# Window mixing on Trainium2: all of a step's statistics pieces ahead of the four residual additions

**Profile.** One profiled execution on the slowest core, in us unless ns is written; L12 is line 12 of the kernel. 1 busy time (PEld: TensorE's weight loads), 2 busy tenths in 40 slices (PEclk: granted clock), 3 DMA queues, 4 the chain that ended last, 5 costly groups with the idle time before them and its releaser, 6 DMA issues. The chain is left out here.

```text
span 2488.8 us, 66780 instructions
## 1 busy us (share of the span) xinstructions
PE 2364.8 (95%) x25485; PEld 1886.2 (76%) x25485; DVE 1992.4 (80%) x2652; ACT 1495.8 (60%) x1864; POOL 1099.0 (44%) x1477
## 2 busy tenths in 40 slices
PE   5999799999999999799999999999999889999998
PEld 5889687777787788577888888888888656666666
DVE  7887588787688786788888888888888578888775
ACT  5777576665566566566677677667767433443342
POOL 6722387787787787300000000000000068888887
PEclk9999899999999999899999999999999999999999
DMA  7874688988889889988888888888888677777774
GB/s 283 342 293 177 212 301 313 325 294 306 307 281 323 320 282 321 267 204 204 206 213 208 208 208 210 207 207 212 210 206 209 215 251 271 279 278 271 270 271 135
DMA packets 300877, 628.38 MB, mean 252 GB/s; under 512 B 50688, under 2 KB 252160, under 8 KB 291456
## 3 DMA queue, kind: packets, MB, share of 16 engines
q1 hardware_dynamic: 295616, 590.90, 77.1%
q10 hardware_dynamic: 4048, 31.11, 3.5%
q0 software_dynamic: 1008, 3.67, 0.4%
HBM read 327.81 MB, written 300.94 MB: 253 GB/s over the span
## 5 line engine op out<-in xcount | busy, mean ns | idle before, releaser
L1901 POOL TENSOR_TENSOR ql<-image,qh 128x1024 fp32r<-128x1024 f32 x128 | 305.3, 2410 | 971.4 <-ACT qh L1929 971.4
L1555 PE MATMUL c_ps<-dh,wh 128*128 128x512 f32 x1152 | 463.5, 402 | 17.5 <-DVE wl L1706 13.1
L1470 ACT ACTIVATE dh<-image 128x1632 fp32r<-128x1632 f32 x192 | 301.5, 1570 | 266.7 <-PE c_ps L1555 250.6
L1555 PE MATMUL c_ps<-dh,wl 128*128 128x512 f32 x1152 | 455.0, 395 | 0.0
L1555 PE MATMUL c_ps<-dl,wh 128*128 128x512 f32 x1152 | 453.6, 394 | 1.3 <-issue 1.3
L1664 DVE TENSOR_TENSOR dl<-image,dh 128x1632 fp32r<-128x1632 f32 x192 | 356.4, 1856 | 72.2 <-ACT dh L1470 72.2
L1125 PE MATMUL o_ps<-xh,wqh 128*128 128x512 f32 x768 | 320.8, 418 | 11.0 <-issue 7.6
L1125 PE MATMUL o_ps<-xl,wqh 128*128 128x512 f32 x768 | 304.6, 397 | 0.0
L1125 PE MATMUL o_ps<-xh,wql 128*128 128x512 f32 x768 | 303.4, 395 | 0.0
L1555 PEld LDWEIGHTS c_ps<-dh,wh 128*128 128x128 f32 x1152 | 217.7, 189 | 70.1 <-DVE wl L1706 13.2
L1555 PEld LDWEIGHTS c_ps<-dl,wh 128*128 128x128 f32 x1152 | 217.3, 189 | 53.4 <-issue 1.3
(11 more groups left out here) (210 smaller groups left out, 5024.0 us busy)
## 6 DMA issues: line engine op xcount, KB each, us to landing
qkv_scratch<-stage SPq DMA_DIRECT2D x384, 408.0 KB, 4.0
image<-qkv_scratch SPq DMA_DIRECT2D x189, 816.0 KB, 6.3
qr_scratch<-qs SPq DMA_DIRECT2D x128, 256.0 KB, 3.0
yq_scratch<-qy SPq DMA_DIRECT2D x64, 512.0 KB, 6.7
image<-qr_scratch SPq DMA_DIRECT2D x128, 256.0 KB, 6.2
image<-yq_scratch SPq DMA_DIRECT2D x128, 256.0 KB, 5.9
ox<-x_scratch SPq DMA_DIRECT2D x8, 4096.0 KB, 14.8
out<-ox SPq DMA_DIRECT2D x7, 4096.0 KB, 12.7
```

The costliest lines, as they stand in the source:

```text
L1470: act.activation(dh[kind][:, :], raw[kind], ACT.Copy).then_inc(hi_ready, 1)
L1555: last = pe.matmul(c_ps[:, m, :], w[hp][:, kind, part, o:o + P], cells[:, :, HALF * dy:HALF * dy + HALF * NB], start=(k == 0), stop=(k == 5))
L1901: pool.tensor_tensor(two_of(ql, n, tp), two(n, tp), two_of(qh, n, tp).bitcast(F32), ALU.subtract)\
```

**Old kernel.**

- time, median of 3 runs: 2491.38 us (2490.16 to 2492.57)
- profiled execution, own time: 2490.49 us
- its span, first to last instruction: 2488.8 us
- mean granted TensorE clock: 0.984
- busy: PE, PEld, DVE: 2364.8 us (95%), 1886.2 us (76%), 1992.4 us (80%)
- busy: ACT, POOL: 1495.8 us (60%), 1099.0 us (44%)
- L111 mbst, from 0 to 480 us: 144 times, 92.8 us busy, 682 ns each
- L698 image, from 0 to 480 us: 64 times, 68.7 us busy, 1076 ns each

**Computes.**

```python
x = x + _L0_conv_ref(_gn(x), w, b)     # x: 8 x 256 x 64 x 64, window mixing
x = x + _L1_conv_ref(_gn(x), ...)      # projections, 5x5 depthwise, linear attention

def _gn(v, G=32, eps=1e-05):           # group norm: mean and variance of 8 channels x 4096 points
    ...
    return ((g - m) / jnp.sqrt(s + eps)).reshape(v.shape)

def _L0_conv_ref(x, w, b):
    ...                                # pad by 4 on each side, cut into 8 x 8 windows
    y = jnp.einsum('nhjd,hij->nhid', xw, w) + b[None, :, :, None]   # 16 heads, 64 x 64 weights
    ...                                # windows back into the image, padding cut off
```

**Change tried.** All pieces of a step that are left after the chain are made before the first addition. Until now one was made behind each addition, and what was left, behind the fourth.

```diff
                 if image is not None:
                     scale()
+                for _ in pieces:
+                    pass
                 for n in range(BACKS):
                     add_back(s, n)
-                    next(pieces, None)
-                for _ in pieces:
-                    pass
```

**Predicted.** TensorE was taken to set the pace in a mixing step, its later turn-backs waiting for VectorE's additions. Six images at +2.4 us less 0.5 us given back add 11.4 us: 2503 us predicted, likely 2497 to 2508 us.

**Outcome.** Slower: a run takes 0.6% more time than it did.

The changed kernel took 2505.09 us (median of 6 runs, 2502.00 to 2507.51) against 2491.59 us (6 runs, 2488.97 to 2492.64) on the same chip. The ratio is 1.006, 95% interval 1.005 to 1.0071, which is +12.5 to +17.7 us: slower, and inside the forecast range of 2497 to 2508 us. The profiled execution took 2504.37 us, its span is 2502.4 us.

A forecast was written before the change was run, and what follows sets the result against it.

The forecast's parts named there:

- The delay of the turn-backs: Chain steps: five pieces of 0.6 us delay the first addition 3.0 us, the fourth turn-back and next mixing +2.4 us.
- The step without a chain: Other half of each image: VectorE idles 2.59 us, five pieces take 3.0 us, nearly all hide: +0 to 0.4 us.
- What the dense additions give back: Mixing's third quad loses its 0.30 us wait, group sum its 0.24 us, chain begins sooner: about 0.5 us per image.
- The sum: Six images with eight pieces in their chain step: 6 x (2.4 - 0.5) = 11.4 us added, predicting 2503 us.
- The other side: Turn-backs have unseen slack, only returns at the step's end count, 6 x 0.9 us less: 2486 us; chance of faster 0.04.
- Nothing behind the mixing absorbs it: After the mixing: the projections need all images, so nothing there can absorb the 11.4 us.

**Why the prediction was right, and which terms were off.**

The main cause of the measured +13.5 us is the five statistics pieces that now stand between the norm chain and the first residual addition in an image's first step. In a turn-back TensorE transposes a quarter of the mixing's result back to channels; the third of the four can't start until that addition has freed its PSUM banks, and TensorE waits 3.0 us there. This is so in the steps in which VectorE also makes the norm's scale and shift (the chain steps). With the pieces moved ahead in these chain steps alone, the kernel took 14.7 to 24.4 us more than before; with them moved in the other steps alone, 3.7 to 9.7 us less.

- **The delay of the turn-backs, forecast +2.4 us per image: right.** The forecast took 0.6 us for a piece, 3.0 us at the first addition and one piece less, 2.4 us, at the second. Measured from the group sum, the third turn-back starts 10.07 us later where it was 7.16 us (+2.91), and at full clock the next mixing follows it after 2.28 us where it was 2.88 (-0.60): +2.31. With two of the five pieces put behind the fourth addition, the wait was 1.80 us in place of 3.00, again 0.6 us for each piece.
- **The step without a chain, forecast 0 to +0.4 us: right, at its lower end.** VectorE had 2.59 us idle there, and five pieces take 3.0 us, but even with all eight pieces ahead it idles 0.32 us before the first addition. The idle time had grown: no piece stands behind the chain step's additions any more, so VectorE begins its pieces 4.10 us after the start of the step's mixing (180.41 - 176.31) where it was 4.80 (167.74 - 162.94).
- **What the dense additions give back, forecast 0.5 us per image: too small.** From the start of the mixing in a chain step to its group sum it was 4.92 us (4.93 in the rows shown, 147.97 to 152.90), and it became 4.15 (189.73 to 193.88): 0.77 us. With only this part of the change, an image took 27.57 us against 28.37. The forecast added up the idle times that the rows show, 0.30 us before the third quad and 0.24 before the group sum. From start to start these two stops cost more: half of the 4.15 us is 2.08, and the third quad came 2.55 us after the first (150.52 - 147.97), which is 0.47 lost, and the group sum 2.38 us after the third quad, which is 0.30 lost. That the chain begins sooner gave next to nothing more: from the group sum to the second turn of the next half's pixels it was 2.51 us and became 2.49, as the first turn's wait of 0.41 us for the bias additions went and the second turn's wait for the variance grew from 0.53 to 0.88.
- **The sum, 6 x (2.4 - 0.5) = 11.4 us: a term was missing.** At full clock an image costs 29.91 less 28.37, or 1.54 us, which is 2.31 less 0.77; six make 9.2 us. The term that the forecast did not have is TensorE's clock: in five of six images it fell from 2.4 to 1.2 GHz about the end of the 3.0 us wait, and the two turn-backs behind it took 3.2 to 3.4 us to the next mixing in place of 2.28. With 24 transposes of no use filling that wait, the clock stayed at 1.00 in all six images and the kernel took 2.7 to 9.0 us more than before, where without them it was 12.5 to 17.7. In the traces the six images grew by 14.5 us, from 171.45 to 185.98. Of these, 8.1 us are there at full clock too (179.59 us with the transposes; it is less than 9.2 because three images of the kernel before took 0.2 to 0.6 us more than 28.37). The other 6.4 us are the clock, but for about 0.6 us in the image whose clock did not fall, where VectorE waited 0.47 us for a DMA. One gain was not counted either: in the last stretch of the mixing, behind the six images, pieces are made only in two steps without a chain, and it became 1.0 us shorter (40.20 against 41.22). So the forecast of 2503 came near to 2505 partly by luck: a give-back that was sized too small and a clock loss that was not sized at all have opposite signs.
- **The other side, 2486 us if the turn-backs had slack: refuted.** They had none in the chain steps. It took a give-back of 0.9 us per image, where the forecast's own sum took 0.5; the part that gains, alone, showed 0.80. So the number is about what that part gives by itself (2483.01 us against 2488.93).
- **Nothing behind the mixing absorbs it: right.** The last group sum of the mixing came 265.01 - 250.87 = 14.1 us later, the end of the kernel 13.6 us later (spans 2502.4 and 2488.8).

What the clock does in any one execution stays partly open: behind the same 3.0 us wait it fell in five images of six in one trace and in two of six in another with the same order of work in the chain steps.

**What to carry to other kernels.**

Filler work belongs where its engine is waiting, and this differs between steps that share the same code: one step hid eight pieces in front of its additions, the other had no room for five. Ask of each step which instruction frees the buffer that the critical engine needs next, and put nothing ahead of it unless the filler's engine idles there anyway. Where it did, in the steps without a chain, moving the pieces ahead was even a gain, 0.8 us per image. In the chain step, two of the five pieces put behind the last addition made an image at full clock 1.2 us shorter (28.73 us against 29.91), which is all of their own time. When a change adds a wait of some microseconds on TensorE, count also what the clock may lose behind it.

**What the runs showed of the hardware.**

- TensorE's granted clock fell from 1.00 to 0.50 about the end of a wait of 3.0 us between dense stretches, and stood at 0.50 in the windows from 81.20 to 83.60 us. The price was about 1.0 to 1.4 us per fall: the two turn-backs took 3.2 to 3.4 us up to the next mixing instead of 2.28, and the five images with a fall took 30.91 to 31.34 us against 29.91 to 30.01 with the wait filled. The Trainium skill, "TensorE: Matmul & The Clock Gate", section "Part 1: The HAM clock gate", lists two states that the activity of the engine switches between, 1.2 and 2.4 GHz. The windows agree, with 0.50 and 1.00 and mixtures of the two where a window spans the change.
- The fall is not certain. In the mixing, by one trace of each kernel, there was none in the kernel before, whose waits there were up to 0.76 us; one in six images behind waits of 1.80 to 1.89 us; two and five in six behind waits of 3.0 us; none where transposes of no use filled the wait.
- A stop of TensorE between dense matmuls costs more than the idle time shown in front of it: 0.30 us of idle was 0.47 us from start to start, and 0.24 us was 0.30.
- bn_stats of 128 x 512 elements shows 682 ns each in a list of instructions, but eight in a row took 4.84 us, 0.6 us each: neighbours overlap in the trace, so a row of them is priced by the run and not by the mean.
